# A wait ahead of the eighth transfer of x: rows 24 to 31 are asked for once eight units are scaled

## The chip, the cores and the metric

The kernel runs on 8 NeuronCores of one Trainium2 chip (trn2). Cores 0 to 3 lie on one die, cores 4 to 7 on the other. All cores run the same program; each owns 8 of the 64 batch elements of the output, but every core computes the whole similarity matrix for itself, from all of x. The metric is the device time in microseconds (us) of the slowest core. PE is TensorE's matmul, PEld its weight load, DVE is VectorE, ACT is ScalarE, POOL is GpSimd and SP is SyncE, which here only issues transfers.

## The reference, cut to what matters

x is 64 x 128 x 512 (batch, length, node). The first layer builds a graph on the 512 nodes from x alone:

```
xn = transpose(x, (2, 0, 1))                        # 512 x 64 x 128
x_norm = xn / max(norm(xn, axis=-1), 1e-12)
mean_sim = einsum('nbl,mbl->nm', x_norm, x_norm) / 64   # 512 x 512
A  = mean_sim at the 153 largest of each row (not the node itself), else 0
An = dinv[:, None] * A * dinv[None, :],  dinv = rsqrt(A.sum(axis=0))
x  = layernorm(x + An applied to (x weighted by adj) + bias)
```

The second layer is a gated attention over each batch element (two kernel matrices from W_lang and W_grav, values by W_V, output by W_O), again with residual and layernorm. Nothing of the second layer is touched here; it waits for the graph, and so for mean_sim.

## The kernel before, in words

The first stage, `similarity`, forms mean_sim. For each of the 64 rows b of x (a row is 128 x 512, 256 KB) the column norms are taken, the row is scaled, split into a high and a low part, and multiplied with itself on TensorE, summed in PSUM over all 64 rows. Everything in it is laid out by two tables:

- `CHUNKS = [1, 1, 2, 4, 4, 4, 8, 8, 8, 8, 8, 8]`: how many rows one transfer brings. Chunk 7 is the second of those with 8 rows: rows 24 to 31, 2 MB. They land in `x_ring`, which holds 32 rows.
- `UNITS = [1, 1] + [2] * 31`: how many slices (rows) are scaled and multiplied at a time. Unit 7 is slices 12 and 13; eight units are units 0 to 7. Chunk 6 is units 9 to 12, chunk 7 is units 13 to 16.

SP issues the transfers in chunk order on one queue. Chunks 0 to 7 fill the ring and have no wait. From chunk 8 on a transfer overwrites old rows and waits on the counter `scaled`: chunk 8 until 5 units are scaled, chunk 9 until 9. The weights and small inputs (`later_loads`) follow the last chunk on the same queue.

Per chunk k, in the order of the work: ACT squares it in one piece or two halves (`square`, L304, it waits for `x_in[k]`), DVE folds the squares in halves ("eight", "four", "two", "one", L281; "four" of an 8-row chunk waits for both squares), PE sums over the length (`reduce`, L422), ACT takes roots (L312), DVE inverts and widens them (`invert`, L359 and L363), PE spreads them over the partitions (`expand`, L430). Per unit u: DVE scales (`scale`, L372, which counts up `scaled`), ACT makes the high part (`hi`, L319), DVE the low part (`lo`, L378), PE multiplies (`gram`, L439, L443, L446).

The engines run strictly in the order written by three tables, `TENSOR_BEFORE`, `SCALAR_BEFORE` and `VECTOR_BEFORE`: the steps named under u come ahead of hi(u), lo(u) or gram(u) on their engine. The entries around the change:

```
SCALAR_BEFORE: 5: "root5 squarehigh6 squarelow6", 7: "squarelow7 squarehigh7", 9: "root6 squarehigh8 squarelow8"
VECTOR_BEFORE: 5: "scale6 scale7 four6 scale8", 6: "two6", 7: "one6 four7", 8: "invert6 two7 scale9 one7", 9: "scale10"
TENSOR_BEFORE: 5: "warm9", 6: "reduce6", 7: "expand6", 8: "reduce7", 9: "expand7"
```

So ACT squares chunk 7 ahead of hi(7), DVE folds it ("four7") ahead of lo(7) and of invert(6), and PE does expand(6) ahead of gram(7). "warm9" is nine multiplications of zeros that keep PE busy.

Of the kernel before, what the change touches and what calls it, by code (L numbers as in the profile page):

```python
# [56 lines left out]
HH = ((0, 1), (1, 3), (1, 2), (2, 3))  # L57
HH_DIRECT = (2, 3)
START_WARM = 16
LATER_LOADS_AFTER = len(CHUNKS) - 1  # L60


# [151 lines left out]
def similarity(nc, block, sb, sem, c, banks, x, later_loads, raw, w_rows, sq, four_parts, small_in, weights_in, shared):  # L214
# [3 lines left out]
    with ExitStack() as scope:  # L218
# [24 lines left out]
        scaled, hi_ready, lo_ready, grams_done = sem("scaled"), sem("hi_ready"), sem("lo_ready"), sem("grams_done")  # L243
# [5 lines left out]
        def ring_rows(first, count):  # L249
            return slice(first % RING_ROWS, first % RING_ROWS + count)  # L250
# [4 lines left out]
        def units_until(row):  # L255

            return UNIT_OF[row - 1] + 1
# [26 lines left out]
        @block.sync  # L284
        def _(sp):
            for k, rows in enumerate(CHUNKS):
                if FIRST_ROW[k + 1] > RING_ROWS:
                    sp.wait_ge(scaled, units_until(FIRST_ROW[k + 1] - RING_ROWS))
                sp.dma_start(x_ring[:, ring_rows(FIRST_ROW[k], rows), :],
                             x[FIRST_ROW[k]:FIRST_ROW[k] + rows].rearrange("b (p j) n -> (b p) j n", j=rows)  # L290
                             ).then_inc(x_in[k], 16)
                if k == LATER_LOADS_AFTER:
                    later_loads(sp)
# [117 lines left out]
        def _(pe):  # L411
# [52 lines left out]
            def send_away(_):  # L464

                for t in range(NT):
                    nc.tensor.matmul(banks[t][:, tile_cols(t)], c["ident"][:], c["away"][:], start=False, stop=False,
                                     skip_group_check=True)

            def keep_warm(products, started=True):  # L470

                for _ in range(products):
                    nc.tensor.matmul(banks[5][:], idle_tile[:, 0:P], idle_tile[:], start=not started,  # L473
                                     stop=not started, skip_group_check=True)

            pe.wait_ge(idle_filled, 1)
            keep_warm(START_WARM, started=False)
            pe.wait_ge(filled, FILLED)
# [1217 lines left out]
```

## Time and profile before

| | us |
|---|---|
| median of 3 runs | 304.51 (303.7 to 304.58) |
| the profiled execution | 304.0 |
| its span on the slowest core (core 4) | 302.3 |
| PE busy, core 4 | 293.1 (97% of the span) |
| DVE busy | 226.4 (75%) |
| ACT busy | 150.3 (50%) |
| similarity stage, core 4 | about the first 143 us |

The device time is 1.7 us above the span of the slowest core. All starts below are microseconds from the first instruction of the core in question, so the same moment has slightly different numbers on different cores. [...] "DMA share" is the mean busy share of the core's 16 DMA engines. Of a transfer the page of issues gives the time from issue to landing.

### The profile page before, as it was taken

Reading aid. Unit: us, or ns where it says so; the run is one execution under the profiler, and the core shown is the slowest. Engines: PE = TensorE matmul, PEld = TensorE weight load, DVE = VectorE, ACT = ScalarE, POOL = GpSimd, SP = SyncE. Lnnn points to the kernel's source line nnn. Section 1 sums busy time; section 2 is a strip of 40 time slices with the busy share of each in tenths; the row PEclk is TensorE's granted clock in tenths of the full one; section 3 lists DMA queues with packets and bytes.
Section 4 is the critical chain, followed back from the end, with each engine's and each line's share of the span. In section 5 each row is a group of like instructions: output and inputs, shape, how many; then the busy total and the mean of one; then the engine's idle time right before and its main releaser. Section 6 shows DMA issues by size and latency. Waiting matters only on the chain.

```text
span 302.3 us, 4100 instructions; the slowest of 8 cores (280.9 to 302.3 us)
## 1 busy us (share of the span) xinstructions
PE 293.1 (97%) x1515; PEld 243.2 (80%) x1518; DVE 226.4 (75%) x405; ACT 150.3 (50%) x257; POOL 40.8 (14%) x62
## 2 busy tenths in 40 slices
PE   8999999999999999999999999999999999999992
PEld 3777699999998989988897697666888988887870
DVE  0799999996899597794899783019897455577984
ACT  3566955614342641395294265003546333736874
POOL 4000000000000000000046491810000020121310
PEclk9999888888888888888888885899999999999998
DMA  7999760707694000000400000002200000000033
GB/s 201 325 322 338 243 242 1 271 9 285 237 321 140 0 2 0 0 2 1 139 3 0 3 2 0 0 0 73 66 2 0 2 0 2 0 0 2 2 139 139
DMA packets 7318, 26.56 MB, mean 88 GB/s; under 512 B 1024, under 2 KB 1152, under 8 KB 6144
## 3 DMA queue, kind: packets, MB, share of 16 engines
q1 hardware_dynamic: 7296, 26.28, 26.2%
q8 instruction: 12, 0.20, 0.2%
q14 instruction: 10, 0.08, 0.1%
HBM read 24.18 MB, written 2.10 MB: 87 GB/s over the span
## 4 chain that ended last, share of the span: by engine, by line
PE 87%; DVE 9%; issue 2%; ACT 1%; ACTq 0%; DVEq 0%
PE bank L439 20%; PE bank L446 10%; PE bank L1101 8%; PE bank L1099 8%; PE bank L1100 8%; PE bank L627 6%; PE bank L620 5%; PE bank L422 3%; PE bank L617 3%; PE bank L443 2%; DVE sq L281 2%; DVE xn L372 2%; PE bank L473 2%; PE bank L430 2%; PE bank L595 2%
## 5 line engine op out<-in xcount | busy, mean ns | idle before, releaser
L439 PE MATMUL bank<-xn_lo,xn_hi 128*128 128x512 f32 x256 | 105.3, 438 | 0.3 <-DVE xn_lo L378 0.2
L446 PE MATMUL bank<-xn_hi 128*128 128x256 f32 x256 | 76.8, 300 | 0.0
L439 PEld LDWEIGHTS bank<-xn_lo,xn_hi 128*128 128x128 f32 x256 | 55.3, 216 | 8.6 <-DVE xn_lo L378 1.0
L446 PEld LDWEIGHTS bank<-xn_hi 128*128 128x128 f32 x256 | 55.6, 217 | 2.9
L319 ACT ACTIVATE xn_hi<-xn 128x1024 fp32r<-128x1024 f32 (+1 forms) x33 | 33.3, 1028 | 26.6 <-DVE xn L372 25.5
L372 DVE TENSOR_TENSOR xn<-x_ring,bank 128x1024 f32<-128x1024 f32 (+1 forms) x33 | 38.5, 1182 | 5.9 <-PE bank L430 5.9
L378 DVE TENSOR_TENSOR xn_lo<-xn,xn_hi 128x1024 fp32r<-128x1024 f32 (+1 forms) x33 | 38.8, 1186 | 0.3
L281 DVE TENSOR_TENSOR sq<-sq 128x512 f32<-128x512 f32 (+2 forms) x25 | 31.4, 1260 | 0.0
L304 ACT ACTIVATE sq<-x_ring 128x2048 f32<-128x2048 f32 (+2 forms) x18 | 30.5, 1714 | 1.8 <-DMA x_ring<-in_x 1.8
L760 POOL CAST ml_hi<-full 128x512 fp32r<-128x512 f32 (+3 forms) x4 | 1.8, 450 | 150.6 <-ACT full L716 150.6
L312 ACT ACTIVATE root<-bank 128x32 f32<-128x32 f32 (+3 forms) x12 | 2.3, 189 | 36.3 <-PE bank L422 36.2
L443 PE MATMUL bank<-xn_hi 128*128 128x256 f32 x64 | 19.1, 298 | 0.0
L716 ACT ACTIVATE full<-bank 128x512 f32<-128x512 f32 (+3 forms) x25 | 10.6, 444 | 16.7 <-PE bank L620 8.0
L627 PE MATMUL bank<-four_parts 128*128 128x512 f32 (+3 forms) x96 | 17.8, 352 | 0.0
L627 PEld LDWEIGHTS bank<-four_parts 128*128 128x128 f32 x96 | 16.4, 220 | 1.0
L1469 DVE TENSOR_TENSOR t_lo<-bank,t_hi 128x512 fp32r<-128x512 f32 x16 | 10.7, 682 | 6.6 <-ACT t_hi L1264 6.5
L620 PE MATMUL bank<-raw_o,raw_v 128*128 128x512 f32 x24 | 15.4, 800 | 0.0
L1418 DVE TENSOR_TENSOR w_rows<-bank,column 128x512 f32<-128x512 f32 x8 | 5.2, 686 | 13.4 <-ACT column L741 13.4
L1264 ACT ACTIVATE t_hi<-bank 128x512 fp32r<-128x512 f32 x16 | 9.3, 593 | 10.2 <-PE bank L1101 10.1
L473 PE MATMUL bank<-idle_tile 128*128 128x512 bf16 x41 | 12.7, 457 | 1.4 <-DVE idle_tile L381 1.3
L443 PEld LDWEIGHTS bank<-xn_hi 128*128 128x128 f32 x64 | 14.0, 219 | 0.0
L359 DVE RECIPROCAL inv<-root 128x32 f32<-128x32 f32 (+3 forms) x12 | 3.4, 284 | 14.1 <-ACT root L312 14.1
(265 smaller groups left out, 584.5 us busy)
## 6 DMA issues: line engine op xcount, KB each, us to landing
x_ring<-in_x SPq DMA_DIRECT2D x6, 2048.0 KB, 11.1
x_ring<-in_x SPq DMA_DIRECT2D x3, 1024.0 KB, 12.0
x_sb<-in_x_own SPq DMA_DIRECT2D x8, 256.0 KB, 6.3
out<-raw_o SPq DMA_DIRECT2D x8, 256.0 KB, 2.1
raw_l<-in_L_gnn_W_lang SPq DMA_DIRECT2D x1, 1024.0 KB, 12.5
raw_g<-in_L_gnn_W_grav SPq DMA_DIRECT2D x1, 1024.0 KB, 14.3
raw_v<-in_L_gnn_W_V SPq DMA_DIRECT2D x1, 1024.0 KB, 15.7
raw_o<-in_L_gnn_W_O SPq DMA_DIRECT2D x1, 1024.0 KB, 17.5
```

Of the source, the lines that this page charges most:

```text
L281: engine.tensor_tensor(sq[:, k % 2, 0:half, :], sq[:, k % 2, 0:half, :], sq[:, k % 2, half:2 * half, :], ALU.add).then_inc(done, 1)
L304: nc.scalar.activation(sq[:, k % 2, first:last, :], x_ring[:, ring_rows(FIRST_ROW[k] + first, last - first), :], ACT.Square).then_inc(squa ...
L319: nc.scalar.activation(xn_hi[:, slots(u), :], xn[:, slots(u), :], ACT.Copy).then_inc(hi_ready, 1)
L372: nc.vector.tensor_tensor(xn[:, slots(u), :], x_ring[:, ring_rows(FIRST_SLICE[u], UNITS[u]), :], norm_bank(k)[:, None, :].to_broadcast([P, ...
L378: nc.vector.tensor_tensor(xn_lo[:, slots(u), :], xn[:, slots(u), :], xn_hi[:, slots(u), :].bitcast(F32), ALU.subtract).then_inc(lo_ready, 1)
L439: nc.tensor.matmul(banks[t][:], left, xn_lo[:, s, :], start=start, stop=stop and t > 0, skip_group_check=True)
L443: nc.tensor.matmul(banks[0][:, a * P:(b + 1) * P], left, xn_hi[:, s, a * P:(b + 1) * P], start=False, stop=stop, skip_group_check=True)
L446: return nc.tensor.matmul(hh(banks, t).rearrange("p (m n) -> p m n", n=P), left, blocks[:, a:b + 1:b - a, :], start=start and t in (0, 2), ...
L620: last = nc.tensor.matmul(bank[:], raw["v"][:, k, tile_cols(t)], raw["o"][:, k, :], start=(k == 0), stop=(k == NT - 1))
L627: last = nc.tensor.matmul(target, parts[a][:, k, tile_cols(t)], parts[b][:, k, 0:width(kind, t)], start=(k == 0 and n_pass == 0), stop=(k ...
L1099: nc.tensor.matmul(out_ap, lh, rh, start=first, stop=False)
L1100: nc.tensor.matmul(out_ap, lh, rl, start=False, stop=False)
```

## The change

One condition and one wait are added to SP's loop; the constants are new. No instruction is removed, and no table of the other engines is touched.

```diff
@@ -57,6 +57,7 @@
 HH_DIRECT = (2, 3)
 START_WARM = 16
+HELD_CHUNK, HELD_UNITS = 7, 8
 LATER_LOADS_AFTER = len(CHUNKS) - 1
@@ -284,6 +285,9 @@
         @block.sync
         def _(sp):
             for k, rows in enumerate(CHUNKS):
+                if k == HELD_CHUNK:
+
+                    sp.wait_ge(scaled, HELD_UNITS)
                 if FIRST_ROW[k + 1] > RING_ROWS:
                     sp.wait_ge(scaled, units_until(FIRST_ROW[k + 1] - RING_ROWS))
                 sp.dma_start(x_ring[:, ring_rows(FIRST_ROW[k], rows), :],
```

SP's queue before, from its start to the first of the later loads. The rows of shape 128x4096 are chunks 6 to 11 (8 rows of 512 on each of 128 partitions):

```order
L289 DMA x_ring<-in_x 128x512 x2
L289 DMA x_ring<-in_x 128x1024
L289 DMA x_ring<-in_x 128x2048 x3
L289 DMA x_ring<-in_x 128x4096 x2
L289 DMA x_ring<-in_x 128x4096 [waits scaled] x4
L150 DMA adj_sb<-in_adj 128x128
```

The same stretch of SP's queue now:

```order
L293 DMA x_ring<-in_x 128x512 x2
L293 DMA x_ring<-in_x 128x1024
L293 DMA x_ring<-in_x 128x2048 x3
L293 DMA x_ring<-in_x 128x4096
L293 DMA x_ring<-in_x 128x4096 [waits scaled] x5
L151 DMA adj_sb<-in_adj 128x128
```

Chunk 7 has moved from the transfers without a wait to those with one. The order of the queue is as it was, so chunk 8, whose own condition (5 units) is weaker than the new one (8), now stands behind it too. On the other engines the instructions and their waits are the same.

## Rows read from the trace of the kernel before

**Rows 1.** Page, part 1: busy time, share of the span, instructions.

```profile
PE 293.1 (97%) x1515; PEld 243.2 (80%) x1518; DVE 226.4 (75%) x405; ACT 150.3 (50%) x257; POOL 40.8 (14%) x62
```

**Rows 2.** Spans and mean granted clock of six of the eight cores.

```profile
core 0: 285.5 us, clock 0.984
core 1: 280.9 us, clock 0.993
core 2: 301.8 us, clock 0.889
core 3: 301.5 us, clock 0.888
core 4: 302.3 us, clock 0.889
core 5: 301.8 us, clock 0.896
```

**Rows 3.** Windows, core 4: length; PE, PEld, DVE, ACT, POOL busy; PEclk; DMA; GB/s.

```profile
30.00:32.00 2.00, 2.00 (x15) 1.80 (x14) 2.00 (x3) 2.00 (x3) 0.00 (x0) 1.00 1.02 336
32.00:34.00 2.00, 2.00 (x12) 1.82 (x11) 2.00 (x2) 2.00 (x3) 0.00 (x0) 0.83 1.01 319
...
60.00:130.00 70.00, 70.00 (x382) 63.49 (x381) 59.09 (x57) 26.62 (x27) 0.00 (x0) 0.81 0.32 110
180.00:185.00 5.00, 5.00 (x36) 5.00 (x35) 0.38 (x3) 2.17 (x4) 2.20 (x3) 0.71 0.00 0
185.00:190.00 5.00, 5.00 (x7) 2.21 (x8) 3.24 (x7) 2.76 (x5) 0.28 (x1) 0.50 0.00 0
190.00:195.00 5.00, 5.00 (x19) 3.49 (x18) 0.00 (x0) 0.60 (x1) 5.00 (x5) 0.92 0.00 0
```

**Rows 4.** Timeline of ACT, core 4: start, duration, line, what, count.

```profile
32.90 3.69 ACT L304 ACTIVATE sq<-x_ring 128x2048 f32<-128x2048 f32 x2
36.51 1.99 ACT L319 ACTIVATE xn_hi<-xn 128x1024 fp32r<-128x1024 f32 x2
```

**Rows 5.** Timeline of DVE, core 4; the last row is core 5's.

```profile
30.11 2.35 DVE L372 TENSOR_TENSOR xn<-x_ring,bank 128x1024 f32<-128x1024 f32 x2
32.37 2.28 DVE L281 TENSOR_TENSOR sq<-sq 128x2048 f32<-128x2048 f32 x1
34.58 1.21 DVE L372 TENSOR_TENSOR xn<-x_ring,bank 128x1024 f32<-128x1024 f32 x1
...
41.92 1.22 DVE L378 TENSOR_TENSOR xn_lo<-xn,xn_hi 128x1024 fp32r<-128x1024 f32 x1
43.05 0.35 DVE L359 RECIPROCAL inv<-root 128x32 f32<-128x32 f32 x1
43.44 0.43 DVE L363 TENSOR_SCALAR inv_wide<-inv 128x512 f32<-128x512 f32 x1
...
30.77 2.34 DVE L372 TENSOR_TENSOR xn<-x_ring,bank 128x1024 f32<-128x1024 f32 x2
```

**Rows 6.** Timeline of PE, core 4 (expand 6, reduce 7, expand 7), and core 5's expand 6.

```profile
45.04 0.70 PE L430 MATMUL bank<-ident,inv_wide 128*128 128x128 f32 x4
49.01 1.12 PE L422 MATMUL bank<-rows,sq 128*128 128x8 f32 x8
53.52 0.70 PE L430 MATMUL bank<-ident,inv_wide 128*128 128x128 f32 x4
...
45.70 0.70 PE L430 MATMUL bank<-ident,inv_wide 128*128 128x128 f32 x4
```

**Rows 7.** Chunk 7 on core 4: issue in SP's timeline, and its time to landing.

```profile
4.82 0.66 SPq L289 DMA_DIRECT2D x_ring<-in_x  x1
...
x_ring<-in_x SPq DMA_DIRECT2D x1, 2048.0 KB, 27.2
```

**Rows 8.** Chunk 8 on core 4, issue and time to landing.

```profile
23.84 0.33 SPq L289 DMA_DIRECT2D x_ring<-in_x  x1
x_ring<-in_x SPq DMA_DIRECT2D x1, 2048.0 KB, 13.5
```

**Rows 9.** Issue to landing: core 4's chunk 10, core 5's, core 1's; core 6's chunk 9.

```profile
54.02 0.33 SPq L289 DMA_DIRECT2D x_ring<-in_x  x1
x_ring<-in_x SPq DMA_DIRECT2D x1, 2048.0 KB, 8.1
...
54.67 0.33 SPq L289 DMA_DIRECT2D x_ring<-in_x  x1
x_ring<-in_x SPq DMA_DIRECT2D x1, 2048.0 KB, 10.2
...
x_ring<-in_x SPq DMA_DIRECT2D x1, 2048.0 KB, 7.7
...
x_ring<-in_x SPq DMA_DIRECT2D x1, 2048.0 KB, 11.9
```

## The prediction

> **What bounds the kernel now.** I read the page's busy times first, then the spans of the cores, then windows over the first stage, and last the timelines of ACT, DVE and PE around the moment at which chunk 7 is used. The busy times [rows 1] say that PE is the bound, at 97% of the span. The spans [rows 2] say that there are two groups of cores: 2 to 5 need about 302 us at a mean clock near 0.89, cores 0 and 1 281 to 286 us at 0.98 or more. The metric follows cores 2 to 5. The windows of core 4 [rows 3] show why: its clock is at 1.00 until 32 us, at 0.81 from there on, and in the 70 us from 60 to 130 PE is busy for all 70. A delay of PE inside this stage is therefore handed on in full on the cores that count: no idle time lies behind it that could absorb it before the stage ends.
>
> How close is chunk 7 to being late already? On core 4 it is issued at 4.82 and needs 27.2 us, since it waits behind the others, so it lands at 32.0 [rows 7]. ACT starts to square it at 32.90 [rows 4]. The cover is 0.9 us. Any later landing is seen by ACT almost at once.
>
> **What the change adds.** One wait on SP, no instruction on any other engine. I follow it on core 4, then on core 5.
>
> Issue. The eighth unit (unit 7) is the second of the two scalings that begin at 30.11 and end at 30.11 + 2.35 = 32.46 [rows 5]. What SP does after such a wait is seen at chunk 8, which waits for unit 4: it starts at 23.84 [rows 8], and for chunk 7 I add the same few hundredths: issue at 32.49, in place of 4.82. The scalings of units 6 and 7 need only chunks up to 5, so the new wait cannot move its own trigger, and no cycle arises. The queue stands empty from the landing of chunk 6 until then.
>
> Transfer. 2 MB on a queue of its own that has run empty is what chunk 10 shows: 8.1 us on core 4, 10.2 on core 5, 7.7 on core 1. The longest of such a transfer, with one still running ahead of it, is 11.9 [rows 9]. All eight cores ask at almost the same time here, as they do for chunk 10, and each asks for chunk 8 directly behind. Call this time T. Its bounds are 7.7 and 11.9. I take the cores' own values, 8.1 and 10.2.
>
> From landing to PE. Let s be the start of ACT's squaring, 0.1 after the landing. The two squares take 3.69 [rows 4]. DVE's "four7" waits for both and holds DVE for 2.21 (its twin, from 32.37 to the next start at 34.58 [rows 5]); behind it stand in order lo(7), invert(6), its widening: starts at 41.92, 43.05, 43.44, the last 0.43 long, so 1.95 from the start of lo(7) to the end [rows 5]. The high part that lo(7) needs is ready 1.06 after the squares, well inside "four7" (two of them take 1.99 [rows 4]). PE's next step is expand(6), ahead of gram(7), and starts 0.05 after the widening. Sum: 3.69 + 0.06 + 2.21 + 1.95 + 0.05 = 8.0 us from s to expand(6). The step that chunk 7 holds up on PE is thus not its own work but that of chunk 6, because DVE's list puts "four7" ahead of "invert6".
>
> Before, expand(6) started at 45.04 on core 4 [rows 6], directly after gram(6). Now it starts at 32.49 + T + 0.1 + 8.0 = 40.6 + T. The delay is T - 4.45. On core 5 all starts are later by 0.66 (30.77 against 30.11 [rows 5], 45.70 against 45.04 [rows 6]), and the delay is the same function of T.
>
> - core 4: T = 8.1, delay 3.6, span 302.3 + 3.6 = 305.9
> - core 5: T = 10.2, delay 5.8, span 301.8 + 5.8 = 307.6
> - bounds of T: 7.7 gives 3.2, 11.9 gives 7.5
>
> Core 5 (or core 2 or 3, if their T is like it) sets the end: +5.3 us against the 302.3 of before. Before, the slowest cores lay within 0.8 us of each other, so the largest T counts, not the mean.
>
> **What hides the rest.** Chunk 8 was issued at 23.84 and landed at 37.3 [rows 8], 5.3 us after chunk 7. Now it follows chunk 7 directly and lands 5 to 8 us behind it. It is needed by hi(9), lo(9), invert(7) and expand(7). PE reaches expand(7) 53.52 - 45.04 = 8.5 us after expand(6) [rows 6], so at s + 16.5; from the landing of chunk 8 the path takes 0.1 + 3.7 + 1.1 + 1.1 + 0.4 + 0.5 = 6.9 us. It is in time if chunk 8 lands no more than 9.6 us behind chunk 7. I cost it at nothing, with 1.6 to 4 us of slack. Chunk 9 had to wait for unit 8 (scaled by 35.8 [rows 5]) and now lands behind chunk 8; it is used another eight microseconds of PE work later and costs nothing. reduce(7) before gram(8) needs "one7", which DVE ends some 3 us after the widening, when PE is still in gram(7). The later loads are issued a few microseconds later and used after 140 us.
>
> **The clock.** PE now stands still for the length of the delay, 3.6 to 5.8 us. What a light stretch does to the clock is seen once: in 180 to 185 us, with 36 small multiplications, it falls, is 0.50 in 185 to 190, and is back towards 1.00 by 195 [rows 3]. From the means, the half level held (0.81 - 0.71) / 0.31 x 5 + 5 + some tenths, about 6.9 us. If gram(7) begins at half the clock, each microsecond of that loses 1 - 0.50 / 0.81 = 0.38 us. Part of such a stretch lies in the idle time itself. Bounds: 0 (it doesn't fall, or is back) and 0.38 x 6.9 = 2.6; I take 1.0, for 2.6 us of work at the half level. A gain from this level is excluded, since it is the lower one.
>
> [...]
>
> **Sum.** 5.3 (core 5 with its transfer) + 1.0 (clock) = 6.3 us on the profiled 304.0, so 310.3. The profiled run stands 0.5 below the median of 304.51, within the spread of those runs (303.7 to 304.58). I round down to 310.0, because the 0.81 level can be left for a while in the gap, which would give a little back (next part).
>
> **Rivals.**
>
> 1. *The limit on the clock is not held.* The slow cores lose 16 to 21 us to the 0.81 level: it begins at 32 us [rows 3], at a moment at which DMA share is 1.0 and PE is full, and only on cores 2 to 5. The change empties the queue of every core from 26 to 32.5 us and lets every PE stand still around 45 to 50. If either keeps the level from being set, or ends it for good, cores 2 to 5 run like core 0 (285.5) with the delay of 5 to 7: 292 + 1.7, about 294. Against it: multiplications stay dense up to 45 us, beyond the moment at which the level was set; and before, it came back to 1.00 only after 190 us, though the load on PE was light from 180 on, longer than the new gap. If it is left for some ten microseconds and set again, 10 x 0.19 = 1.9 us come back, and the time is 308. [...]
> 2. *The transfer is hidden after all.* The delay vanishes at T = 4.5. Then the time is 304 to 305. For it speaks only that chunk 8 landed 5.3 us behind chunk 7 [rows 7, 8], so the bare rate can be high; but that leaves out the time from issue to the first bytes. No 2 MB transfer on any core took under 7.7.
> 3. *A cascade.* Chunk 8 lands more than 9.6 us behind chunk 7, since sixteen transfers of 2 MB are now asked for at once. Then expand(7) is late too: at 11.9 us behind, 2.3 us more, and PE has a second gap: 312 to 314.
> 4. *It doesn't do what it says*: if SP passed the wait early, chunk 7 would land as before. The queue shows the wait at its place; this is worth next to nothing.
>
> **How the numbers follow.** Forecast 0.75; rival 1 as a lasting gain 0.11, rival 2 0.03, rival 3 0.10, rival 4 0.01. The forecast's own range is 306.5 (T like core 4's everywhere, a little clock given back) to 313 (T near 11.9, half the clock term). For 8 in 10 I take 304.5 to 314, which leaves out the lasting gain and the far end of the cascade. A measurement of this kernel tells about 0.3%, 0.9 us, from no change. Faster by more than that: only by rival 1, 0.11. Within it: rivals 2 and 4 and a mixture of half a gain, 0.05. Slower: 0.84.
>
> **What would show it.** In the profile of the changed kernel: chunk 7 issued at 31.5 to 33.2 us, landing at 40 to 43.5; ACT idle before the square of L304 for 2 us or more, released by the transfer; DVE idle before "four7"; expand(6) on PE at 48.5 to 51.5 with 3.5 to 6 us of idle time in front, the only long gap of the stage; PE full again up to the end of the stage, which lies later by the same amount; clock at 0.50 for some microseconds around 50, then 0.81 on cores 2 to 5. The prediction is wrong if the landing comes less than 7 us after the issue, if a second gap stands before expand(7), or if cores 2 to 5 show 1.00 after 60 us.

## The result: 2.3% faster, by a clock level, and against the forecast

The changed kernel takes 297.71 us (median of 10 runs, 295.71 to 310.35) against 304.41 us (303.7 to 304.75). The ratio is 0.9766, with a 95% interval from 0.9737 to 0.9796. The forecast was 310.0 us and a range from 304.5 to 314.0. (The 310.35 is an execution with the 0.81 level on two cores; the ratio leaves it out.)

The spans of the cores in the profiled execution of the changed kernel:

```profile
core 0: 291.4 us, clock 0.972
core 1: 296.4 us, clock 0.967
core 2: 291.3 us, clock 0.978
core 3: 291.5 us, clock 0.971
core 4: 292.9 us, clock 0.972
core 5: 296.1 us, clock 0.967
```

Against [rows 2] two things have happened at once. Cores 2 to 5 have lost 6 to 11 us of span and their clock has gone from 0.89 to 0.97. Cores 0 and 1, which were at full clock already, have become longer by 6 and 15.5 us. Of core 1's 15.5 some 5 do not come from the change: in the kernel before it had no fall of the clock between 165 and 200 us (1.00 there, mean of the span 0.993, 280.9 us), while core 0 with that fall (0.90 there, 0.984) took 285.5.

The busy times of the page, and TensorE's granted clock (PEclk; 1.00 is full speed) over 40 slices of the span, in tenths:

```profile
PE 278.1 (94%) x1518; PEld 227.5 (77%) x1518; DVE 226.3 (76%) x405; ACT 150.4 (51%) x257; POOL 40.8 (14%) x62
PEclk9999997599999999999999995999999999999998
```

PE's busy time (core 1 here, core 4 in [rows 1], the slowest of each) fell by 15 us with the same instructions, since most of them are shorter: from 60 to 130 us the 128x512 multiplications of gram take 0.396 us at the median where they took 0.436. The clock has no stretch of 8s any more; it has a new dip in the seventh and eighth slice.

Windows of core 1, the slowest (columns as in rows 3):

```profile
26.00:32.00 6.00, 5.66 (x37) 5.00 (x38) 5.97 (x9) 5.20 (x6) 0.00 (x0) 1.00 0.00 0
...
44.00:48.00 4.00, 0.82 (x6) 0.46 (x4) 0.00 (x0) 3.34 (x2) 0.00 (x0) 1.00 0.97 303
48.00:52.00 4.00, 0.00 (x0) 0.00 (x0) 3.60 (x3) 3.65 (x5) 0.00 (x0) 0.52 1.04 315
52.00:58.00 6.00, 5.39 (x19) 4.81 (x20) 5.89 (x8) 3.46 (x3) 0.00 (x0) 0.50 0.49 201
...
60.00:130.00 70.00, 70.00 (x435) 62.61 (x434) 67.32 (x64) 33.56 (x32) 0.00 (x0) 1.00 0.40 137
```

From 26 to 32 us the DMA engines do nothing. From 44.8 to 52.6 PE stands still, the clock falls to 0.50 at about 48.2, and PE works at that level from 52.6 to 58.4, for 5.8 us. From 60 to 130 PE does 435 multiplications where it did 382 [rows 3]: the level is 1.00 and not 0.81.

Core 4 shows the stretch in which the two kernels part, first in the kernel before, then in the changed one:

```profile
26.00:32.00 6.00, 5.92 (x40) 5.18 (x39) 5.97 (x8) 5.20 (x6) 0.00 (x0) 1.00 0.99 325
```
```profile
26.00:32.00 6.00, 5.84 (x38) 5.17 (x39) 5.97 (x9) 5.20 (x6) 0.00 (x0) 1.00 0.00 0
```

PE, DVE and ACT are busy alike to 0.1 us, the transfers are there or not. In the kernel before 0.81 follows at 32 us, in the changed kernel it doesn't.

The path of chunk 7 on core 1: SP's issue, then ACT, DVE and PE (start, duration; in brackets the idle time before and what ended it):

```profile
33.11 0.80 SPq L293 DMA_DIRECT2D x_ring<-in_x  x2
```
```profile
44.66 3.71 ACT L308 ACTIVATE sq<-x_ring 128x2048 f32<-128x2048 f32 x2 [11.03 <-DMA x_ring<-in_x]
```
```profile
48.40 2.29 DVE L282 TENSOR_TENSOR sq<-sq 128x2048 f32<-128x2048 f32 x1 [7.97 <-ACT sq L308]
50.61 1.22 DVE L382 TENSOR_TENSOR xn_lo<-xn,xn_hi 128x1024 fp32r<-128x1024 f32 x1
51.75 0.35 DVE L363 RECIPROCAL inv<-root 128x32 f32<-128x32 f32 x1
52.13 0.43 DVE L367 TENSOR_SCALAR inv_wide<-inv 128x512 f32<-128x512 f32 x1
```
```profile
52.61 1.11 PE L434 MATMUL bank<-ident,inv_wide 128*128 128x128 f32 x4 [7.79 <-DVE inv_wide L367]
```

This is the forecast chain, step by step: issue, transfer, squares, "four7", lo(7), invert(6), widening, expand(6). From ACT's start to expand(6) it is 52.61 - 44.66 = 7.95 us (forecast 8.0). The transfer took 11.5 us, from 33.11 to ACT's start at 44.66, in place of 10.2. So the cost is there and larger than forecast: 7.8 us of idle time, and 2.6 to 2.9 us lost in the 5.8 us of work at 0.50, make 10.4 to 10.7; core 1 stands 10.7 above the 285.7 of a core at full clock (core 1 of e10). The loss is an estimate: 2.9 is half of the 5.8, by the ratio of the clocks; 2.6 follows from a pair of multiplications, L443 and L450, which takes 0.64 us there and 0.35 at 1.00. The time is lower all the same, because the level is gone.

### The profile page after: what moved, and what is told of

It is laid out like the page before. It is cut to its first block, busy times and chain, and to the rows that moved or that the text cites. A ratio compares the mean times of both kernels' runs of the same rounds, so it can differ in the third digit from the quotient of the medians.

```text
span 296.4 us, 4103 instructions; the slowest of 8 cores (291.3 to 296.4 us)
## 1 busy us (share of the span) xinstructions
PE 278.1 (94%) x1518; PEld 227.5 (77%) x1518; DVE 226.3 (76%) x405; ACT 150.4 (51%) x257; POOL 40.8 (14%) x62
## 4 chain that ended last, share of the span: by engine, by line
PE 73%; DVE 20%; issue 4%; ACT 2%; ACTq 0%; DVEq 0%
PE bank L443 19%; PE bank L450 9%; PE bank L1105 8%; PE bank L1103 8%; PE bank L1104 8%; PE bank L426 3%; DVE sq L282 3%; PE bank L447 2%; DVE xn L376 2%; PE bank L477 2%; PE bank L624 2%; DVE left L871 2%; PE bank L434 2%; DVE over L808 1%; DVE top L862 1%
## 5 line engine op out<-in xcount | busy, mean ns | idle before, releaser
L443 PE MATMUL bank<-xn_lo,xn_hi 128*128 128x512 f32 x256 | 96.7, 408 | 0.9 <-DVE xn_lo L382 0.9
L450 PE MATMUL bank<-xn_hi 128*128 128x256 f32 x256 | 72.7, 284 | 0.0
L443 PEld LDWEIGHTS bank<-xn_lo,xn_hi 128*128 128x128 f32 x256 | 49.3, 192 | 9.6 <-DVE xn_lo L382 1.5
L450 PEld LDWEIGHTS bank<-xn_hi 128*128 128x128 f32 x256 | 49.2, 192 | 2.8
L282 DVE TENSOR_TENSOR sq<-sq 128x512 f32<-128x512 f32 (+2 forms) x25 | 31.5, 1260 | 8.0 <-ACT sq L308 8.0
L447 PE MATMUL bank<-xn_hi 128*128 128x256 f32 x64 | 18.2, 284 | 0.0
L720 ACT ACTIVATE full<-bank 128x512 f32<-128x512 f32 (+3 forms) x25 | 10.7, 452 | 14.2 <-PE bank L624 6.3
L631 PE MATMUL bank<-four_parts 128*128 128x512 f32 (+3 forms) x96 | 16.2, 324 | 0.7 <-ACT full L720 0.7
L631 PEld LDWEIGHTS bank<-four_parts 128*128 128x128 f32 x96 | 14.2, 189 | 2.3 <-ACT full L720 1.4
L434 PE MATMUL bank<-ident,inv_wide 128*128 128x128 f32 x48 | 7.9, 289 | 8.4 <-DVE inv_wide L367 8.4
L1473 DVE TENSOR_TENSOR t_lo<-bank,t_hi 128x512 fp32r<-128x512 f32 x16 | 10.7, 682 | 6.6 <-ACT t_hi L1268 6.5
L477 PE MATMUL bank<-idle_tile 128*128 128x512 bf16 x44 | 13.6, 458 | 1.3 <-DVE idle_tile L385 1.3
L1268 ACT ACTIVATE t_hi<-bank 128x512 fp32r<-128x512 f32 x16 | 9.3, 594 | 10.2 <-PE bank L1105 10.1
L434 PEld LDWEIGHTS bank<-ident,inv_wide 128*128 128x128 f32 x48 | 5.8, 147 | 10.3 <-DVE inv_wide L367 9.9
L624 PE MATMUL bank<-raw_o,raw_v 128*128 128x512 f32 x24 | 13.6, 720 | 0.0
```

What stands on the lines that cost most here:

```text
L282: engine.tensor_tensor(sq[:, k % 2, 0:half, :], sq[:, k % 2, 0:half, :], sq[:, k % 2, half:2 * half, :], ALU.add).then_inc(done, 1)
L443: nc.tensor.matmul(banks[t][:], left, xn_lo[:, s, :], start=start, stop=stop and t > 0, skip_group_check=True)
L447: nc.tensor.matmul(banks[0][:, a * P:(b + 1) * P], left, xn_hi[:, s, a * P:(b + 1) * P], start=False, stop=stop, skip_group_check=True)
L450: return nc.tensor.matmul(hh(banks, t).rearrange("p (m n) -> p m n", n=P), left, blocks[:, a:b + 1:b - a, :], start=start and t in (0, 2), ...
L631: last = nc.tensor.matmul(target, parts[a][:, k, tile_cols(t)], parts[b][:, k, 0:width(kind, t)], start=(k == 0 and n_pass == 0), stop=(k ...
```

## The experiments

Eighteen runs of eight kernels follow, on five chips. That the chips differ turned out to be the main fact. I name them B to F in order, and A the chip of the comparison above. That both kernels of that comparison ran on one and the same chip is taken for granted here and not shown; whether it is one of B to F is not known. For its ten timed executions of the kernel before the level is read from the time. The kernel before ran beside the others on every chip:

| chip | kernel before, us | executions with 0.81 on some cores | clock of those cores |
|---|---|---|---|
| A | 304.41 (303.7 to 304.75) | all | 0.89 |
| B (e1 to e4) | 287.6 (287.2 to 287.9) | 0 of 7 | |
| C (e5 to e7) | 301.6 (301.3 to 302.1); once 287.4 | 12 of 13 | 0.91 |
| D (e8 to e11) | 287.5, or 301.5 to 320.2 | 4 of 13 | 0.81 to 0.93 |
| E (e12 to e15) | 287.6, or 301.3 to 302.3 | 5 of 7 | 0.91 |
| F (e16 to e18) | 287.0 to 287.7, or 303.6 to 304.5 | 5 of 11 | 0.89 |

The same program takes 287.6 us where no core leaves 1.00 for 0.81, and 301.6 or 304.4 where some do. In every execution that shows it and whose clocks are on record the level is on one to three pairs of cores (0 and 1, 2 and 3, 4 and 5, 6 and 7). The traces show it in two places. In those of A and F it begins at 32 us (mean clock of the core 0.89, 304 us for the kernel before). In those of C and E (e7 and e14) it begins at 177 to 185 us, in the second layer (mean 0.91, 301.6 us). A third kind was never traced: single executions on B, C and D took 312 to 327 us, with at least one pair at a mean of 0.81 to 0.85. This is core 4 of e7 on chip C, windows:

```profile
60.00:130.00 70.00, 70.00 (x433) 62.48 (x432) 66.40 (x72) 36.59 (x44) 0.00 (x0) 1.00 0.38 118
...
172.00:176.00 4.00, 4.00 (x15) 2.56 (x14) 0.98 (x2) 0.54 (x1) 2.94 (x3) 0.95 0.00 0
176.00:180.00 4.00, 4.00 (x17) 3.34 (x16) 0.00 (x0) 0.06 (x1) 3.92 (x5) 0.84 0.00 0
180.00:285.00 105.00, 104.64 (x456) 85.74 (x456) 65.50 (x145) 44.04 (x85) 9.59 (x7) 0.81 0.05 13
```

Two theories stood against each other for the early level, the one at 32 us. Q: it is set by full transfers beside dense multiplications around 26 to 32 us, and the emptied queue avoids it. G: PE's gap at 45 us keeps it away or ends it. Beside them S: the change itself costs some 10 us everywhere.

### The price at one clock level: the change again (e5, e13), the kernel before (e6)

Both kernels unaltered.

> The changed kernel unaltered, on whatever chip this call meets. The kernel before took 287.6 us on the chip of the first four experiments and 304.4 on the chip of the comparison, so the 0.81 level belongs to a chip as well as to a kernel. Theory S (the change costs some 10 us of work and half clock everywhere, and gains only where the kernel before falls to 0.81): on a chip where the kernel before takes about 287.6, this takes 296 to 298, 3.3% slower; where it takes about 304.4, 296 to 298 again, 2.3% faster. Theory N (the change is a gain by itself): faster than the kernel before on either chip.

> The kernel before unaltered, for a profile on this chip. Theory S: on a chip with about 287.6 us every core shows 1.00 from about 6 to 165 us; on one with about 304.4 some cores show 0.81 from about 32 us. The landings of chunk 7 and 8 are the same on both, near 32 and 38 us.

> The changed kernel unaltered, on a further chip or one met before. Theory S: in executions without the 0.81 level 294 to 298 against 287.6 of the kernel before; in executions with it about 310 against 301.6 if it comes late, so slower by 8 to 10 us in either. A gain only where the kernel before is at 0.81 from 32 us on (304.4) and this one isn't.

| chip | no core at 0.81: change / before | late level: change / before |
|---|---|---|
| C | 293.84 and 297.35 / 287.44 | 310.4 to 310.8 / 301.6 |
| E | 295.71 (295.65 to 295.91) / 287.6 | 310.55 / 301.6 |

On E the ratio at full clock is 1.0283 (1.0239 to 1.0327). At equal level the change is slower by 6 to 10 us on every chip on which both ran. Theory S stands, and the change is no gain by itself. (The 293.84 is below what was expected, 296 to 298.) A fourth execution of the change with the level on C, 311.17 us, has one pair at 0.88, as the early level would give; it was not traced. e6, the kernel before on C, took 287.44 and 301.81; in the profiled 287.44 core 0 has a DMA share of 1.03 from 26 to 32 us beside 5.92 us of PE, and its clock stays at 1.00 after it. Full traffic alone does not set the level.

The account for chip A, if it too takes 287.6 at full clock (core 0 there had 285.5, and 1.7 above the span is 287.2): the kernel before gives up 304.4 - 287.6 = 16.8 us to the level, the change gives up none of it in 11 of 12 executions and pays 297.7 - 287.6 = 10.1 us; the difference is the 6.7 us of the result.

### Only the gap: ACT kept busy (e2, e9, e14, e17)

The kernel before with four more squares on ACT, 7.7 us, ahead of its squares of chunk 7. The transfers are as early as ever. The additional squares write values that the real ones overwrite. The constants (chunk 7, 4 squares) and the new counter are not shown.

```diff
+                if (k, part) == (STALL_CHUNK, "low"):
+                    for n in range(STALL_SQUARES):
+                        nc.scalar.activation(sq[:, k % 2, 0:4, :],
+                                             x_ring[:, ring_rows(FIRST_ROW[k - 1], 4), :], ACT.Square
+                                             ).then_inc(stalled, 1)
+                        act.wait_ge(stalled, n + 1)
```

> The kernel before, nothing held; ACT does four more squares (8 us in all) ahead of its squares of chunk 7, so PE has a gap of about 4 us at 45 us as in the changed kernel, with the transfers as early as before. Theory Q: 0.81 from 32 us on cores 2 to 5 and held through the gap, time about 304.4 + 4 + 1 = 309. Theory G: level absent or ended by the gap at about 50 us, time 294 to 299.

> The kernel before with four more squares on ACT, transfers early, PE's gap of 4.5 us kept, again. On a chip where the kernel before takes about 304.4: theory Q says 0.81 from 32 us on and about 309 to 312; theory G says no 0.81 and 294 to 296. On a chip without the level 295 by both.

> The kernel before with ACT kept busy for 8 us more, the gap alone. At full clock 294.8, as on two chips. Where the kernel before takes 304.4: theory Q about 309 to 312, theory G 294 to 296.

> ACT kept busy for 8 us, gap on PE, transfers early. At full clock 294.8; with the late level 308. Where the kernel before takes 304.4: theory Q 309 to 312, theory G 294 to 296. If it is the transfers that count for the late level too, it shows in as many executions as for the kernel before.

On B 294.94 us (294.55 to 295.04) against 287.59, ratio 1.0257 (1.0240 to 1.0275); on D 294.5 to 294.9 in three executions and 307.9 in one; on E 307.9 to 308.8 in six of six, late level; on F 308.2 to 309.9 in six of six, early level. PE's gap on core 1 of the first run, before expand(6):

```profile
49.21 1.11 PE L437 MATMUL bank<-ident,inv_wide 128*128 128x128 f32 x4 [4.46 <-DVE inv_wide L370]
```

This gives the price of such a gap with no transfer late: 4.46 us of idle time, and the rest of the 7.35 us, 2.9, put down to the half level behind it (0.50 from 49.2 to 54.8 us), at full clock. The forecast's term for this was 1.0, bound 2.6, worked out for a core at 0.81.

The run on F decides against G. Windows of core 4:

```profile
26.00:32.00 6.00, 5.92 (x39) 5.24 (x38) 5.97 (x8) 5.23 (x6) 0.00 (x0) 1.00 0.97 314
32.00:34.00 2.00, 2.00 (x13) 1.75 (x11) 2.00 (x2) 2.00 (x2) 0.00 (x0) 0.83 0.99 344
34.00:44.00 10.00, 9.79 (x50) 7.41 (x49) 5.68 (x6) 9.87 (x6) 0.00 (x0) 0.81 0.90 278
44.00:48.00 4.00, 1.09 (x6) 0.71 (x4) 3.69 (x3) 4.00 (x6) 0.00 (x0) 0.81 0.03 10
48.00:50.00 2.00, 1.49 (x9) 1.41 (x10) 1.98 (x3) 1.84 (x2) 0.00 (x0) 0.81 0.00 0
50.00:54.00 4.00, 4.00 (x18) 3.47 (x16) 4.00 (x5) 1.06 (x1) 0.00 (x0) 0.55 0.00 0
54.00:60.00 6.00, 6.00 (x36) 5.56 (x36) 5.47 (x7) 5.02 (x6) 0.00 (x0) 0.81 0.23 44
...
130.00:185.00 55.00, 54.97 (x291) 46.83 (x290) 47.07 (x118) 31.61 (x86) 17.72 (x22) 0.81 0.08 21
185.00:195.00 10.00, 10.00 (x44) 6.86 (x44) 3.46 (x10) 4.93 (x9) 3.08 (x5) 0.74 0.00 0
195.00:285.00 90.00, 89.51 (x449) 73.07 (x449) 57.36 (x124) 38.64 (x73) 13.11 (x10) 1.00 0.04 12
```

The level begins at 32 us, stands through the gap of 3.4 us, gives way to the half level for three microseconds (50.0 to 53.0), is back at 0.81, and ends between 185 and 195 us, as in [rows 3], where no such gap was. This gap of PE neither prevents it nor ends it. Theory G is refuted; so is the part of my rival 1 in which the gap frees the clock. The half level costs less here than at full clock: cores 4 and 5 work 3.1 and 5.4 us at it, and at 0.38 us for each that is 1.2 and 2.1 us, an estimate.

Core 1 of the same execution bounds what Q can say:

```profile
26.00:32.00 6.00, 5.92 (x39) 5.21 (x38) 5.96 (x8) 5.23 (x5) 0.00 (x0) 1.00 1.02 336
32.00:34.00 2.00, 2.00 (x13) 1.65 (x12) 2.00 (x2) 2.00 (x3) 0.00 (x0) 1.00 0.93 295
```

The same traffic and the same work, and no level. Traffic can at most raise the chance of it; what picks the pair of cores is open.

### Empty queue without a gap: the reordered kernel (e12, e16)

The changed kernel, still held until eight units, with the steps of chunk 7 written later. Of the tables only the entries that change are shown.

```diff
-TENSOR: 8: "reduce7", 9: "expand7"
+TENSOR: 10: "reduce7", 11: "expand7"
-SCALAR: 7: "squarelow7 squarehigh7", 9: "root6 squarehigh8 squarelow8", 10: "root7", 11: "squarehigh9"
+SCALAR: 9: "root6 squarelow7 squarehigh7", 10: "squarehigh8", 11: "root7 squarelow8", 12: "squarehigh9"
-VECTOR: 7: "one6 four7", 8: "invert6 two7 scale9 one7", 9: "scale10", 10: "invert7 scale11 scale12", 11: "scale13", 12: "four8"
+VECTOR: 7: "one6", 8: "invert6 scale9", 9: "scale10 four7", 10: "two7 one7 scale11", 11: "scale12 invert7", 12: "scale13 four8"
```

> The changed kernel with the steps of chunk 7 written later: ACT squares it ahead of hi(9) in place of hi(7), DVE folds it behind invert(6) and scale(9), PE reduces it ahead of gram(10) and expands it ahead of gram(11). Chunk 7 is still issued after eight units. The price of the change was put down to these places in the lists: then PE's gap before expand(6) is gone, no 0.50 level at 47 us, and at full clock the time is 287.5 to 289.5, within 2 us of the kernel before. If the price came from the traffic (chunks 7 and 8 together) the time stays at 295 to 298. Where the kernel before falls to 0.81 at 32 us: theory Q (empty queue) 288 to 290, theory G (gap) 304.

> The reordered kernel again: held until eight units, no gap on PE. At full clock 290 to 292.5. Where the kernel before takes 304.4 with 0.81 from 32 us: theory Q (empty queue) 290 to 293, theory G (gap) 305 to 308. Where the level comes late for the kernel before: if the hold lowers its chance, fewer executions of this one than of the kernel before show it (0 of 4 so far, against 5 of 7).

On E 291.63 us (289.98 to 292.33), on F 291.95 (291.8 to 292.15); no core at 0.81 in nine executions. On E that is 4 us below the changed kernel (295.7 there) with the same late transfer. The windows of core 5 on F, and PE's idle times there from 40 to 90 us (two earlier ones, 0.31 and 0.86, the kernel before has too):

```profile
26.00:32.00 6.00, 5.92 (x40) 5.21 (x39) 5.97 (x8) 5.23 (x5) 0.00 (x0) 1.00 0.00 0
...
40.00:60.00 20.00, 18.68 (x117) 16.29 (x116) 15.81 (x17) 11.92 (x10) 0.00 (x0) 1.00 0.77 240
```
```profile
51.70 0.50 PE L443 MATMUL bank<-xn_lo,xn_hi 128*128 128x512 f32 x1 [0.82 <-DVE xn_lo L382]
60.08 0.50 PE L443 MATMUL bank<-xn_lo,xn_hi 128*128 128x512 f32 x1 [0.52 <-DVE xn_lo L382]
64.55 0.50 PE L443 MATMUL bank<-xn_lo,xn_hi 128*128 128x512 f32 x1 [1.16 <-DVE xn_lo L382]
76.02 0.50 PE L443 MATMUL bank<-xn_lo,xn_hi 128*128 128x512 f32 x1 [0.38 <-DVE xn_lo L382]
```

The long gap before expand(6) is gone, and with it the half level. It is replaced by four short waits, 2.9 us in all; the rest of the 4.3 us above the kernel before was not traced. So about half of the change's price, 4.1 of 8.1 us on E, lies in the places of "four7" and of the squares in the lists, where the forecast had put the hold-up; e12 was expected to win back all but 2 us of it and did not.

For the level compare the row from 26 to 32 us with that of core 4 of e17 above, same chip. PE, DVE and ACT are busy alike (5.92, 5.97, 5.23); the DMA share is 0.97 against 0.00. On F the level comes in 15 of 23 executions of the three kernels that have chunk 7 in the queue early (5 of 11, 6 of 6, 4 of 6) and in 0 of 5 of this one. At the same rate five without it would come in (8/23)^5, half a per cent of cases; but the three rates differ, and at that of the kernel before alone, 5 of 11, it is (6/11)^5, 5 per cent. The stronger count is A's: all ten timed executions of the kernel before against one of 12 of the changed one, two kernels that up to 32 us differ in nothing but the transfers. The one has a pair at 0.89, the mean of the early level, so the empty queue is no guarantee. Theory Q is well supported by these counts and not proved: the changed kernel itself didn't run on F, nor the reordered one on A.

### The hold moved to chunk 8 (e4, e11, e15, e18)

```diff
-HELD_CHUNK, HELD_UNITS = 7, 8
+HELD_CHUNK, HELD_UNITS = 8, 9
```

> The hold moved by one transfer: chunk 7 at the start as in the kernel before, chunk 8 only after nine units (35.8 us in place of 23.8). The queue is then full up to 32 us and empty from 32 to 35.8; chunk 8 lands at 44 to 47, which PE hardly notices (a gap under 2 us at expand(7)). Theory Q as stated (traffic up to 32 us sets the level): 0.81 from 32 us, 304 to 306. If a pause anywhere near 32 us is enough: no 0.81, 286 to 292, which would beat both kernels. Theory G: no gap, so 0.81, 304 to 306.

> The hold moved to chunk 8 and nine units, again: queue empty from 32 to 36 us, PE's gap of 1 to 2 us later, at expand(7). On a chip where the kernel before takes about 304.4: theory G says 0.81 as before, since no gap comes near 45 us, 305 to 309; theory Q in the form 'an empty queue near 32 us is enough' says 291. Elsewhere 291, as in the first run.

> The hold at chunk 8 and nine units. At full clock 288 to 292, as on two chips. It met no 0.81 level in ten executions so far. Where the kernel before takes 304.4: theory G 305 to 309, the pause near 32 us enough: 291. If the level comes by chance alone, in as many executions as for the kernel before on this chip.

> Chunk 8 held until nine units. At full clock 288 to 292. No level in 14 executions on three chips. Where the kernel before takes 304.4: 291 if an empty queue near 32 us is enough, 305 to 309 if not. Elsewhere the same count again: no level in any execution, if the hold keeps it away; about as often as for the kernel before, if the zero so far was chance.

At full clock 291.4 on B (290.7 to 291.7), 290.9 on D, 291.1 on E (none of 14 executions with the level). On F, where the level comes early, four of six had it (304.4 to 306.7), two took 291.1 and 291.2. Core 2 of the profiled one of those two, windows:

```profile
26.00:32.00 6.00, 5.92 (x39) 5.21 (x40) 5.97 (x8) 5.20 (x5) 0.00 (x0) 1.00 0.49 178
32.00:36.00 4.00, 4.00 (x23) 2.69 (x22) 4.00 (x3) 4.00 (x4) 0.00 (x0) 1.00 0.00 0
```

The stretch from 26 to 32 us in two halves:

```profile
26.00:29.00 3.00, 2.92 (x20) 2.52 (x21) 2.97 (x5) 2.20 (x3) 0.00 (x0) 1.00 0.89 317
29.00:32.00 3.00, 3.00 (x21) 2.70 (x21) 3.00 (x4) 3.00 (x3) 0.00 (x0) 1.00 0.09 38
```

Chunk 7 is through by about 29 us here (on core 1 at about 31.5), and the queue is all but empty for three microseconds before 32 as well as behind. Yet the level came in four of six executions, no less often than for the kernel before. So a pause that begins shortly before 32 us does not keep it away. If traffic is what counts, it is that from about 24 to 29 us, which this kernel has (DMA share 1.03 from 24 to 26 us and 0.89 from 26 to 29 on core 2) and the reordered one has not (0.10 and 0.00 on core 5 of e16). Q as first stated, full transfers right up to 32 us, does not hold. None of the four with the level was traced.

### A wait that costs nothing (e7, e10)

```diff
-HELD_CHUNK, HELD_UNITS = 7, 8
+HELD_CHUNK, HELD_UNITS = 7, 5
```

> Chunk 7 is held until five units are scaled (about 23.8 us) in place of eight. Chunk 6 is still in the queue then, so the queue never runs empty, and chunk 7 lands at about 32.5 us as before: no gap on PE. The wait alone costs nothing by theory S: the time is within 0.5 us of the kernel before on a chip at full clock. On a chip with the 0.81 level, theory Q (the empty queue avoids it) says 304 as before; if any wait ahead of chunk 7 avoids it, 287 to 289.

> Chunk 7 held until five units, no empty queue and no gap, again. On a chip where the kernel before takes about 304.4: theories Q and G both say 304; if it is 287 to 289, neither the gap nor the empty queue is needed and a shift of a few transfers is enough. Elsewhere the same time as the kernel before.

The wait is there, but the queue never runs empty. On D, without the level, 287.69 us against 287.61, ratio 1.0003 (0.9992 to 1.0014). The wait itself is free. The level came in 3 of 11 executions on D and 5 of 6 on C, about as for the kernel before (4 of 13, 12 of 13). The three on D took 320.5 to 323.2 us and one on C 320.7, the untraced third kind. No chip with the level at 32 us was met, so nothing here bears on theory Q.

### Filling the queue again (e1, e8), and zeros in the gap (e3)

e1 and e8: W_lang and W_grav are loaded ahead of the hold. e3: `7: "warm20 expand6"` in TENSOR_BEFORE of the changed kernel.

```diff
                 if k == HELD_CHUNK:
+                    for name, source in early_weights:      # W_lang, W_grav, 1 MB each
+                        sp.dma_start(raw[name][:], source.rearrange("(t p) d -> p t d", p=P)).then_inc(weights_in, 16)
                     sp.wait_ge(scaled, HELD_UNITS)
```

> The changed kernel, but W_lang and W_grav (1 MB each) are loaded ahead of the held transfer, so that the queue is busy from 26 to about 32.5 us as in the kernel before; chunk 7 is still issued after eight units. Theory Q (the 0.81 level is set by full transfers beside dense multiplications at 26 to 32 us, and the empty queue avoids it): the level comes back at about 32 us on cores 2 to 5, time 308 to 312. Theory G (what matters is PE's gap at 45 to 50 us, or anything later): no 0.81 level, time 296 to 299 as the changed kernel.

> The changed kernel with W_lang and W_grav loaded ahead of the held transfer, again, in the hope of a chip on which the kernel before takes about 304.4 (0.81 from 32 us). There: theory Q (the empty queue keeps the level away) 308 to 312 if the 2 MB of filler is enough, theory G (PE's gap at 45 us does) 296 to 299. On a chip without the level 296 to 299 by both, as in the first run.

> The changed kernel with 20 multiplications of zeros on PE ahead of expand(6), 4.3 us at full clock, in the gap. The half level after the gap should be gone or shorter: per core 6.8 to 10.2 us at 0.50, of which some 5 us of work, cost 2 to 2.5 us. Theory Q: 0.81 stays away, 294 to 296. Theory G: zeros don't load PE, the gap acts as before, the same 294 to 296; if only a fall to 0.50 keeps the level away, it comes back after the gap and the time is 305 to 310.

The filler says nothing on Q: neither B nor D sets the level at 32 us regularly, and the 2 MB were through by about 30 us. Without the level it took 295.6 to 298.6; one of four executions on B and two of four on D had the level (309.6 and twice about 327). That it showed on B at all, where the kernel before had none in seven, stays unexplained.

The zeros do what they should on a core whose transfer is quick. Core 0 of e3, and core 7, the slowest, around expand(6):

```profile
48.90 0.66 PE L434 MATMUL bank<-ident,inv_wide 128*128 128x128 f32 x4 [0.52 <-DVE inv_wide L367]
```
```profile
52.65 1.12 PE L434 MATMUL bank<-ident,inv_wide 128*128 128x128 f32 x4 [3.80 <-DVE inv_wide L367]
```

Core 0 has no half level and a span of 288.6 us. On core 7 the 20 multiplications (4.5 us) end too soon, a gap of 3.8 us stays, the clock still falls to 0.50, and its span of 296.2 sets the time: 296.74 (295.3 to 297.87). The mean over the cores gained, the slowest one did not, and the 294 to 296 that were expected were missed.

## Why the prediction was wrong, by its own steps

- **Issue.** Forecast 31.5 to 33.2 us, measured 32.28 on core 0 and 33.11 on core 1. Right.
- **Transfer.** T was taken as 8.1 to 10.2, with bounds 7.7 and 11.9. Core 0 took 7.9, core 1 11.5. Within the bounds, above the value that I took for the slowest core. That chunk 8, asked for directly behind it, slows it more than anything slowed chunk 10, from which I took the value, is likely and was not isolated.
- **Path.** 8.0 forecast, 7.95 measured. That chunk 7 holds PE up through invert(6) and expand(6) was right.
- **Delay.** T - 4.45 was right for the 0.81 level only. At full clock gram(6) ends earlier, so expand(6) could have started sooner, and the delay is T - 3.7: 7.8 us on core 1 and not 7.
- **Clock after the gap.** Mis-sized: 1.0 taken, 0 to 2.6 as bounds; at full clock it is 2.6 to 2.9 (core 1) and 2.9 (e2), estimates. "For 2.6 us of work at the half level" was too little, it was 5.8 us, and each microsecond loses 0.45 to 0.50 there, by the same estimate, and not 0.38. At the 0.81 level, for which it was worked out, e17 gives 1.2 and 2.1 us, within the bounds.
- **Second gap.** Chunk 8 and 9 costed at nothing: right, PE has no further gap. (The slack should read 1.6 to 4.6 us, 9.6 less 8 and 5; nothing hangs on it.)
- **The 0.81 level.** This step decided, and it failed: the sum was made on the profiled 304.0, with the level in it, and took for granted that cores 2 to 5 would show 0.81 after the gap. They showed 1.00, the sign of being wrong that the prediction itself had named, which gave back 16.8 us against a cost of 10.1. As rival 1 the level had been priced at 16 to 21 us and given 0.11; the 294 us named there were 3.7 too low, since the cost was put at the delay alone, 5 to 7 us. The reason I gave against it was wrong. I argued that multiplications stay dense up to 45 us, beyond the moment at which the level was set; but the row at 32 us also showed a DMA share of 1.0, and the change empties exactly this; by the counts on A and F that is the likely cause. The other half of the argument, that the gap of PE would not free the clock, was right, as e17 shows. No run shows a 0.81 level that is left in the gap and gives time back, for which the forecast was rounded down from 310.3: in e17 the clock of cores 4 and 5 goes from 0.81 to 0.50, inside or soon after the gap, and back to 0.81. A term three times as large as the forecast delay, tied to a row that the change alters, deserved more than 0.11.
- **The sum with the level in it.** The one execution of the changed kernel on A that kept the level took 310.35 us, where the forecast for this case was 310.0. It is a single execution, and errors that cancel are not excluded; but it fits that what failed is the level and not the delay.

The level lasted about as long with PE's gap as without it. On core 5 of the kernel before it stands from 32.4 to 184.8 us, 152 us (moments worked out from windows of 1 us); 3.4 us at 0.50 and 3.6 at 0.81 follow, and the clock is 1.00 from 192 to 280 us. With PE's gap, on core 4 of e17, it stands from 32.2 to 190.0 us, 158 us but for the three at 0.50, and the clock is 1.00 from 195 to 285 us although PE is busy for 89.5 of these 90 us. So a busy PE alone does not hold the level.

## What stays open

Why one chip sets the level at 32 us always, another at 180, a third never; it was not varied. Which stretch of the traffic counts, and why one pair of cores gets the level and another with the same rows does not. What the executions of 312 to 327 us are. Whether the hold also makes the late level rarer: on C and E it came in 5 of 10 executions of the changed kernel and in none of 8 with the reordered or the chunk 8 hold, against 17 of 20 for the kernel before, but also in all six of e14; the counts are small and no part was isolated. The reordered kernel did not run on A. That it would take about 292 us there is an estimate from E and F. At full clock the kernel before, 287.6 us, remains the fastest of all that ran.

## What to carry to other kernels

Before a profiled time is used as the base of a sum, ask which clock level it contains and what stood beside it when the level was set; if the change alters that, the level is the first term and not a rival at the end. Compare kernels on more than one chip when a few per cent are at stake: here the sign of the result depends on it (0.977 on A, 1.028 at full clock on E). And a transfer that is made late should be made late in the written order of the engines too: this recovered 4 of the 8 us here.

## What the runs showed of the hardware

- The 0.81 level is set on pairs of cores, one to three of them in an execution: 2 to 5 in the profiled execution of the kernel before on A, different pairs from execution to execution on C to F.
- Once set, it outlasts a gap of PE of 3.4 us and a stretch at the half level (e17). Where it began at 32 us it stood for 152 us (before, core 5) and 158 us (e17, core 4), where it began at 177 to 185 us it lasted to the end of the kernel (e7, e14).
- On the two chips that set it at 32 us it came more often with DMA traffic before that moment. On F, with PE at 5.9 of 6 us on the traced cores: 15 of 23 executions with it, 0 of 5 with idle transfer engines; on A 10 of 10 against 1 of 12. Traffic that ended before 32 us did not keep it away (e18, 4 of 6; in its trace, of an execution without the level, it ends at 29 to 31.5 us), and cores with full traffic stayed at 1.00 beside others at 0.81 (e17).
- The spread of one 2 MB transfer over the cores, 7.9 to 11.5 us in the changed kernel when all eight ask at 32.0 to 33.1 us of their own count, reaches the metric: PE's gaps on cores 0 and 1, which have these two values, are 4.1 and 7.8 us, and core 1 with its 296.4 us sets the time.
